# Two transformer layers on eight cores: GpSimd's fills, down products and the order of work around the change of layers

## What was changed

Six things are done. In layer 0 GpSimd forms the low part of chunk 7 ahead of one product of the attention (`weighted(1, 2)`); TensorE does the down products of chunk 9 ahead of the attention's addition and not behind the last gate and up products; and VectorE's product of chunk 11 stands ahead of the statistics. At the start of layer 1 the second half is normalised by ScalarE and VectorE, two token tiles each, with the square root ahead of the first eviction and the second eviction behind the normalisation. GpSimd's fills move: the zeros of the second query stack to the start of layer 1, the ones of the last key stack into expert chunks 3 and 4, and the addition of the output bias one chunk on. Three small copies and a multiplication on VectorE are written as `scalar_tensor_tensor` with the same values.

```diff
--- before.py
+++ after.py
@@ -68,7 +68,7 @@
         dve.tensor_tensor(work[:, 1, tokens], mean_e, mean_o, ALU.subtract).then_inc(done, 1)
         dve.tensor_tensor(work[:, 2, tokens], stats[:, tokens, 2], stats[:, tokens, 5], ALU.add).then_inc(done, 1)
         dve.wait_ge(done, 1)
-        dve.tensor_scalar(mean[:, tokens], work[:, 0, tokens], 0.5, None, ALU.mult).then_inc(done, 1)
+        dve.scalar_tensor_tensor(mean[:, tokens], work[:, 0, tokens], -0.5, work[:, 0, tokens], ALU.mult, ALU.add).then_inc(done, 1)
         dve.wait_ge(done, 2)
         dve.scalar_tensor_tensor(work[:, 3, tokens], work[:, 1, tokens], 0.25, work[:, 1, tokens], ALU.mult, ALU.mult).then_inc(done, 1)
         dve.wait_ge(done, 5)
@@ -466,8 +466,9 @@
         hidden_low(6)
         times(1, 2)
         times(1, 3)
+        hidden_low(7)
         weighted(1, 2)
-        for g in range(7, 2 * C0):
+        for g in range(8, 2 * C0):
             hidden_low(g)
             if g >= 2 * C0 - 4 and g < 2 * C0 - 1:
                 n = g - 2 * C0 + 4
@@ -631,11 +632,12 @@
         gate_or_up(0, 1, 1)
         for g in range(1, 2 * C0):
             if g == 2 * C0 - 1:
+                down_chunk(g - 2)
                 pe.wait_ge(attn_ok, KD)
                 pe.wait_ge(hid_ok, 2 * C0 - 1)
                 add_attention(0)
             gate_and_up(g)
-            if g >= 2:
+            if 2 <= g < 2 * C0 - 1:
                 down_chunk(g - 2)
             for c in range(KD):
                 if g in (1, 5):
@@ -1076,8 +1078,8 @@
         dve.wait_ge(x_ffn, TT // 2)
         add_to_x(0, (2, 3), x1_ok)
         dve.wait_ge(x1_ok, TT // 2)
+        product(11)
         statistics(0, rows_ok)
-        product(11)
         dve.wait_ge(rows_ok, TT)
         next_stats_of(dve)
         half = slice(0, TT)
@@ -1404,16 +1406,17 @@
 
     @block.gpsimd
     def _(pool):
-        def ones_of(g, last_done, value):
+        def ones_of(g, last_done, value, halves=(0, 1)):
 
             wait(pool, last_done, value)
-            for half in range(2):
+            for half in halves:
                 row = half * TILE + TILE // 2
                 pool.memset(k_stack[g][row:row + TILE // 2, :, :].bitcast(F32), 1.0).then_inc(ones_ok, 1)
                 pool.wait_ge(ones_ok, 2 * g + half + 1)
 
         pool.memset(q_stack[0][:].bitcast(F32), 0.0).then_inc(padding_ok, 1)
         ones_of(0, padding_ok, 1)
+        pool.memset(q_stack[1][:].bitcast(F32), 0.0).then_inc(padding_ok, 1)
         wait(pool, hi_ok, 4)
         pool.tensor_tensor(rt_lo[:], rt[:], rt_hi[:], ALU.subtract).then_inc(lo_ok, 1)
 
@@ -1463,11 +1466,9 @@
 
         gate_up_low(0)
         gate_up_low(1)
-        pool.memset(q_stack[1][:].bitcast(F32), 0.0).then_inc(padding_ok, 1)
-        ones_of(1, padding_ok, 2)
+        ones_of(1, w_lo_ok, 2)
         down_low(0)
         ones_of(2, d_lo_ok, 1)
-        ones_of(3, ones_ok, 6)
         down_low(1)
         for i in range(C1):
             if 0 < i < C1 - 1:
@@ -1480,7 +1481,9 @@
                 pool.memset(v_sb[:, :, :, HD:HD + 1], 1.0).then_inc(v_rest_ok, 1)
                 pool.memset(zeros[:], 0.0).then_inc(zeros_ok, 1)
                 pool.wait_ge(zeros_ok, 1)
-            if i == SHARED + 2:
+            if i in (SHARED + 1, SHARED + 2):
+                ones_of(3, hid_lo_ok, i + 1, (i - SHARED - 1,))
+            if i == SHARED + 3:
                 add_output_bias()
             if HU - 1 in first_maxima(i, (HU - 1 + SKIPPED) % PLACES):
                 split_maxima(0)
@@ -1838,19 +1841,19 @@
 
         for k in range(KD):
             turned_high(FIRST, k)
+        act.wait_ge(*last_stats_kept)
+        act.activation(small[:], var[:, TT:NT], ACT.Sqrt, bias=eps_col[:]).then_inc(root, 1)
         wait(act, rows_in, 3 * 16)
         high_part(0)
-        act.wait_ge(*last_stats_kept)
-        act.activation(small[:], var[:, TT:NT], ACT.Sqrt, bias=eps_col[:]).then_inc(root, 1)
-        high_part(1)
         wait(act, stat_step, 11)
-        for j in range(TT, NT):
+        for j in range(TT, TT + TT // 2):
             act.activation(x_tok[:, j - TT, :], x_sb[:, j, :], ACT.Identity, scale=rstd[:, j:j + 1],
                            bias=shift[:, j:j + 1]).then_inc(normed, 1)
+        high_part(1)
         act.activation(rt_hi[:], rt[:], ACT.Copy).then_inc(hi_ok, 1)
-        gate_up_high(0)
         for k in range(KD):
             turned_high(SECOND, k)
+        gate_up_high(0)
         gate_up_high(1)
         act.activation(ident_b[:], ident[:], ACT.Copy).then_inc(ident_ok, 1)
 
@@ -2007,10 +2010,10 @@
             for r in range(PART):
                 part = w_parts[:, :, r * LANE:r * LANE + NX]
                 if r < PART - 1:
-                    chain(dve.tensor_copy(part, w_rest[:]))
+                    chain(dve.scalar_tensor_tensor(part, w_rest[:], 1.0, w_rest[:], ALU.mult, ALU.max))
                     chain(dve.tensor_tensor(w_rest[:], w_rest[:], part, ALU.subtract))
                 else:
-                    dve.tensor_copy(part, w_rest[:]).then_inc(w_ready, 1)
+                    dve.scalar_tensor_tensor(part, w_rest[:], 1.0, w_rest[:], ALU.mult, ALU.max).then_inc(w_ready, 1)
 
         def whole_maxima(h):
             halves = half_max[:, h % 2, :].rearrange("p (n k) -> p n k", k=2)
@@ -2066,14 +2069,18 @@
         rows_of_second(range(TT, NT))
         dve.wait_ge(rows_ok, NT)
         last_stats_of(dve)
-        wait(dve, rows_in, 3 * 16)
-        low_part(0)
         half = slice(TT, NT)
         dve.wait_ge(root, 5)
         dve.reciprocal(rstd[:, half], small[:]).then_inc(stat_step, 1)
         dve.wait_ge(stat_step, 10)
         dve.scalar_tensor_tensor(shift[:, half], mean[:, half], -1.0, rstd[:, half], ALU.mult,
                                  ALU.mult).then_inc(stat_step, 1)
+        dve.wait_ge(stat_step, 11)
+        for j in range(TT + TT // 2, NT):
+            dve.scalar_tensor_tensor(x_tok[:, j - TT, :], x_sb[:, j, :], rstd[:, j:j + 1],
+                                     shift[:, j:j + 1].broadcast_to([P, D]), ALU.mult, ALU.add).then_inc(normed, 1)
+        wait(dve, rows_in, 3 * 16)
+        low_part(0)
         low_part(1)
         values(FIRST, 0)
         for k in range(KD):
```

## What the kernel has to compute

```python
def reference(x, ...):                      # x: 4 x 1024 x 256, float32
    xn = layernorm(x)
    x = x + L0_attn(xn) + L0_ffn(xn)
    xn = layernorm(x)
    return x + L1_attn(xn) + L1_ffn(xn)

def L0_attn(h):                             # h is normalised once more, with gain and bias
    q, k, v = h @ Wq.T + bq, h @ Wk.T + bk, h @ Wv.T + bv
    qw = exp((q @ Wqa.T + bqa) / 16);  qw = qw / cumsum(qw);  pq = cumsum(qw * q)
    m = pq * k
    kw = exp((m @ Wka.T + bka) / 16);  kw = kw / cumsum(kw);  pk = cumsum(kw * m)
    return pk * v

def L0_ffn(x):                              # 688 hidden features
    return (silu(x @ lut[gate_idx].T) * (x @ lut[up_idx].T)) @ lut[down_idx].T

def L1_attn(x):                             # 16 heads of 16
    return (softmax(q @ k.T / 4) @ v) @ w_o.T + b_o

def L1_ffn(x):                              # softmax router, best 2 of 8 within the best 2 of 4 groups
    routed = sum_n wmat[:, n] * ((silu(x @ gate_w[n].T) * (x @ up_w[n].T)) @ down_w[n].T)
    return routed + (silu(x @ sh_gate.T) * (x @ sh_up.T)) @ sh_down.T
```

## Where the time went without the edit

| What | Value |
|---|---|
| time, median of 3 runs | 353.85 us (353.14 to 354.20) |
| the profiled execution's own time | 356.86 us |
| its span on the slowest core | 355.1 us (cores: 348.2 to 355.1) |
| TensorE matmul busy | 313.1 us (88%) |
| VectorE busy | 259.8 us (73%) |
| ScalarE busy | 186.0 us (52%) |
| GpSimd busy | 131.7 us (37%) |

### One profiled run, no edit

One profiled execution on the slowest core, in us unless ns is written; L12 is line 12 of the kernel. 1 busy time (PEld: TensorE's weight loads), 2 busy tenths in 40 slices (PEclk: granted clock), 3 DMA queues, 4 the chain that ended last, 5 costly groups with the idle time before them and its releaser, 6 DMA issues.

```text
span 355.1 us, 5500 instructions; the slowest of 8 cores (348.2 to 355.1 us)
## 1 busy us (share of the span) xinstructions
PE 313.1 (88%) x1995; PEld 207.3 (58%) x1995; DVE 259.8 (73%) x407; ACT 186.0 (52%) x335; POOL 131.7 (37%) x120
## 2 busy tenths in 40 slices
PE   1967997896797979966999699999999999999995
PEld 0325664575576858965987578877774343333333
DVE  1998778899969497864828877777759999993013
ACT  3588665230374413325725433343258878877991
POOL 6000000798354283652986858655420000000000
PEclk9998899999999898998869999999999999999999
DMA  5954610196000000018528999200000000000001
GB/s 99 252 120 138 203 55 2 34 268 196 0 2 0 0 1 3 0 18 221 203 90 158 136 139 144 48 2 0 0 6 0 6 0 0 5 1 4 0 2 59
DMA packets 18756, 23.19 MB, mean 65 GB/s; under 512 B 3738, under 2 KB 14586, under 8 KB 18730
## 3 DMA queue, kind: packets, MB, share of 16 engines
q1 hardware_dynamic: 18730, 22.84, 28.4%
HBM read 18.46 MB, written 4.28 MB: 64 GB/s over the span
## 4 chain that ended last, share of the span: by engine, by line
PE 43%; DVE 6%; ACT 3%; DMA 2%; issue 2%; SPq 0%; DVEq 0%; ACTq 0%
PE ps L1646 9%; PE ps L1624 8%; PE ps L53 3%; PE ps L54 3%; PE ps L55 3%; PE ps L1543 3%; PE ps L1635 3%; DMA region<-in_b_o 2%; PE ps L1588 2%; PE ps L1592 2%; PE ps L1590 2%; ACT parts L1823 1%; DVE x_sb L2056 1%; DVE half_max L1935 1%; PE ps L1603 1%
## 5 line engine op out<-in xcount | busy, mean ns | idle before, releaser
L1823 ACT ACTIVATE parts<-ps 128x512 f32<-128x512 f32 x128 | 65.8, 608 | 11.6 <-PE ps L1624 11.3
L2025 DVE TENSOR_REDUCE half_max<-ps 128x1 f32<-128x512 f32 x86 | 53.1, 683 | 3.0 <-PE ps L1635 2.5
L1935 DVE TENSOR_REDUCE half_max<-ps 128x1 f32<-128x512 f32 x42 | 28.9, 689 | 15.5 <-PE ps L1543 15.5
L439 POOL TENSOR_TENSOR stage<-stage 128x512 f32<-128x512 f32 x8 | 14.0, 1758 | 61.3 <-DVE stage L887 61.3
L1646 PE MATMUL ps<-parts,v_sb 128*32 128x512 f32 x256 | 34.1, 604 | 0.4 <-ACT parts L1823 0.4
L491 PE MATMUL ps<-mask,table 128*32 128x464 bf16 (+2 forms) x432 | 27.7, 403 | 6.2 <-DVE mask L825 6.1
L825 DVE TENSOR_SCALAR mask<-region,entry 128x1856 bf16<-128x1856 bf16 (+2 forms) x36 | 26.6, 783 | 0.8 <-PE ps L491 0.5
L898 DVE RECIPROCAL stage<-stage 128x512 f32<-128x512 f32 x8 | 26.7, 3342 | 0.0
L1438 POOL TENSOR_TENSOR hid_parts<-qkv,hid_parts 128x512 fp32r<-128x512 f32 (+2 forms) x14 | 19.0, 1354 | 14.8 <-ACT hid_parts L1816 14.8
L53 PE MATMUL ps<-xt_hi,gu_hi 128*128 128x512 f32 (+2 forms) x56 | 24.3, 434 | 0.0
L432 POOL TENSOR_TENSOR hid_lo<-hid,hid_hi 116x512 fp32r<-116x512 f32 (+1 forms) x12 | 16.4, 1363 | 20.4 <-ACT hid_hi L737 20.4
(11 more groups left out here) (261 smaller groups left out, 824.8 us busy)
## 6 DMA issues: line engine op xcount, KB each, us to landing
k_stack<-k_parts SPq DMA_DIRECT2D x24, 128.0 KB, 9.5
k_parts<-parts SPq DMA_DIRECT2D x4, 512.0 KB, 5.8
region<-in_gate_w SPq DMA_DIRECT2D x2, 704.0 KB, 8.0
region<-in_up_w SPq DMA_DIRECT2D x2, 704.0 KB, 7.4
dn<-in_down_w SPq DMA_DIRECT2D x1, 1408.0 KB, 10.2
x_sb<-in_x SPq DMA_DIRECT2D x2, 512.0 KB, 7.8
q_parts<-parts SPq DMA_DIRECT2D x2, 512.0 KB, 3.1
region<-idx_rows SPq DMA_DIRECT2D x1, 976.0 KB, 7.7
```

Source lines behind the costliest of these rows:

```text
L1823: act.activation(prob_slot(t, j), ps[:, score_bank(HG * t + j), :], ACT.Exp, scale=1.0 / HD ** 0.5).then_inc(exp_ok, 1)
L1935: dve.tensor_reduce(half_max[:, u // HU, c:c + 1], misc, AX.X, ALU.max, negate=True).then_inc(first_reduced, 1)
L2025: dve.tensor_reduce(half_max[:, g % 2, c:c + 1], ps[:, bank_of("reduce", g * HU + u), :], AX.X, ALU.max, negate=True).then_inc(reduced, 1)
```

## A guess before measuring

The prediction took TensorE (88% busy) to bound the kernel. Its terms, 3.2 + 2.2 + 0.6 + 0.9 = 6.9 us, gave a forecast of 347.0 us, between 343.5 and 350.8, with faster at 0.92.

## On the chip

The kernel now needs 0.68% less time.

The changed kernel takes 350.94 us (median of 6 runs, 350.09 to 353.13) against 353.97 us before. The ratio is 0.9932, with a 95% interval of 0.9904 to 0.9961: faster by 0.4 to 1.0%, 3.0 us by the medians and 2.4 us by the ratio, where 6.9 us were forecast. One of the six runs of the kernel before was a slow one of 369.1 us: the median holds it, the ratios here leave such runs out, and without it the median before is 353.85 us. The profiled execution took 350.89 us, its spans 343.0 to 349.2 us.

A forecast was written before the change was run, and what follows sets the result against it.

The forecast's parts named there:

- The end of layer 0: GpSimd's low part of chunk 7 moved ahead removes TensorE's 2.27 us wait and the slow matmuls after it; 3.2 us counted.
- the down products put ahead of the attention's addition fill that time: End of layer 0: VectorE becomes the limit (scans end at 140.2 us), and these products use that time; within 3.2 us.
- The clock in layer 0: Matmuls after the 2.27 us wait run slower for some 3 us; without the gap about 1.5 us should return.
- The start of layer 1: Two tokens on VectorE and one eviction ahead let TensorE start about 2.2 us sooner; 0.6 us more for the clock.
- the landing stays in the way: Start of layer 1: the bias's landing still stands in the way, so 2.2 us is counted of TensorE's 2.91 us wait.
- the 0.6 us counted for the clock: Start of layer 1: a clock gain of 0.6 us, counted beside the 2.2 us of earlier start.
- The routing weights: TensorE waits 1.71 us for them; rewriting two casts (0.80 and 0.60 us) should take 0.9 us off.
- The fills: GpSimd's fills cost no TensorE time: 1.8 us in each of two 5.6 us chunks where GpSimd works 3.3.
- The rival: Fills hold up low parts in two chunks and late keys hold up the output weight: about 356 us; slower 0.03.

## Afterwards

### Why the prediction missed

It forecast the right direction, but 347.0 us, and 350.94 us was measured, just outside its range (343.5 to 350.8). Of its three gains two came and one did not.

**The end of layer 0, forecast at 3.2 us: gave nothing in the time, and this is the main cause of the shortfall.** Its term had three parts: TensorE's wait of 2.27 us for chunk 7's low part, the half clock behind it, and chunk 9's down products as a filling ahead of the attention's addition. With all three reorders of layer 0 undone and the rest of the change kept, the kernel took 350.69 us (ratio to before 0.9902, 0.9887 to 0.9916), no more than the changed kernel's 350.94 us (0.9932). The wait of 2.27 us that was pointed at did go, and so did the half clock behind it, so that the attention's addition begins 1.5 us sooner. What failed is the step "the down products put ahead of the attention's addition fill that time": it took their 1.45 us as saved behind the addition. They had been filling another wait there. Chunk 10's low part comes only at 147.3 us, because ScalarE writes chunk 10's high part behind chunk 11's activation, and that activation needs TensorE's own last gate products. Without chunk 9's products TensorE waits 1.25 us there, then 0.83 us for chunk 11. On the slowest core its waits for low parts sum to 3.0 us over this stretch, against 3.1 us before. With chunk 9's products alone put back, TensorE waits 2.54 us ahead of the addition and not behind it, the stretch from the addition to the layer's end is the same 12.0 us on five of eight cores, and the kernel took 350.09 us. With ScalarE's two operations swapped, the wait of 1.25 us went, the wait for chunk 11 grew from 0.83 to 1.54 us, and the kernel took 350.45 us.

**The clock in layer 0, forecast to return 1.5 us within those 3.2: it came back in one place and was partly lost in another.** Before, the stretch from the addition to the end took 11.96 us on all eight cores. After, it takes 12.0 us on five and 13.5 us on three, where the matmuls behind the new waits take 0.41 instead of 0.28 us. Between them cores with the same waits differ: the granted clock there was 0.50 on the slowest core and 1.00 on another. Layer 0 ends 0.9 us sooner on the mean of the cores of these two executions (154.7 to 153.8 us), and the metric is the slowest core. In four of the five profiled executions of kernels that keep chunk 7's low part ahead, the slowest core was one that fell to the half clock here. Over all runs the slowest core lies 2.7 us above the mean of the cores in the changed kernel, and 2.0 us with the three reorders of layer 0 undone. But the means themselves, 346.9 and 347.1 us, hardly differ, so where the 0.9 us go stays open in part. Two other things that spread the cores lie behind layer 0: the landing of the bias, and half clock on some cores between the router and the turning of its weights.

**The start of layer 1, forecast at 2.2 and 0.6 us: right as far as the noise lets one see.** With the old order put back there alone the kernel took 353.79 us, so the order is worth 2.85 us by the medians and 1.9 us by the ratios to before (0.9985 and 0.9932). The mechanism is shown: the second turning of tokens follows the landing of the bias by 1.8 us on every core, and by 4.1 us with the old order. That the landing stays in the way was right as well: it came 5.5 to 7.8 us behind layer 1's start on the eight cores. With the old order the stretch from the second turning to the router is 0.6 us longer (9.46 against 8.87 us), and in it seven of the eight cores have a granted clock below 1.00 instead of two, which fits the 0.6 us counted for the clock.

**The routing weights, forecast at 0.9 us: right in kind, too small.** With copies in place of the rewritten casts the kernel took 352.50 us, so they are worth 1.6 us by the medians and 0.7 us by the ratios (0.9953 and 0.9932), which are not clear of noise; in the traces the stretch from the router to the turning of its weights is 1.5 us shorter. The term took only the casts' excess (0.80 and 0.60 us against 0.19) and not that of the subtraction behind the second one, which took 1.20 us and ended with a subtraction of GpSimd's; in their place stands one conversion of 0.72 us. The chain of conversions fell from 3.1 to 1.6 us and TensorE's wait from 1.71 to 0.24 us.

**The fills, forecast to cost TensorE nothing: next to no cost is seen, though no run moved them alone.** From the turning of the weights to the first attention values, where two fills now lie, it took 71.27 us before and 71.11 us after, and from there to the end 87.3 and 87.6 us. The rival, slower at 356 us because of the fills and late loads, did not come about.

By the medians the single undoings sum to 4.2 us (2.85 + 1.56 - 0.25), against 3.0 us for the whole change; by the ratios they sum to 1.6 us (1.9 + 0.7 - 1.1), against 2.4 us. The difference changes its sign with the way of counting, so the runs show no part of the change's effect that is left over.

### What to carry to other kernels

Work that is moved ahead of a wait gains only if nothing waited behind its old place: list what was being hidden by it there, on the other engines' queues in their order, before counting its time. Follow the operand of the next matmul back through every queue (here TensorE, VectorE, ScalarE, GpSimd); an engine's early operation that waits for TensorE itself holds up the later one whose input has long been ready. And when the metric is the slowest of eight cores, a gain in the mean of a stage can be lost where its spread grows.

### What the runs showed of the hardware

Some small operations of VectorE last until an operation of GpSimd's ends. Written as a copy, a conversion of 128x32 values took 0.80 us and ended at 190.52 us, with GpSimd's last fill (0.19 us from 190.29). As `scalar_tensor_tensor` two conversions took 0.19 us each beside GpSimd's fills of 1.71 and 0.34 us, and the third took 0.72 us and ended with a subtraction of GpSimd's that reads (189.79 to 190.52 us). In the statistics of the second half the multiplication took 1.34 us beside a fill as `tensor_scalar` and 0.15 us as `scalar_tensor_tensor`, from the timelines before and after:

```profile
157.42 3.65 POOL L1412 MEMSET k_stack<- 32x2048 f32 x2
...
159.76 1.34 DVE L71 TENSOR_SCALAR mean<-stat_work 128x4 f32<-128x4 f32 x1
```

```profile
157.07 3.66 POOL L1414 MEMSET k_stack<- 32x2048 f32 x2
...
159.41 0.15 DVE L71 SCALAR_TENSOR_TENSOR mean<-stat_work 128x4 f32<-128x4 f32 x1
```

The Trainium skill, page "SBUF — State Buffer", section "Who interferes with whom", states that copies, casts and `tensor_scalar` can take the port pair that VectorE shares with GpSimd, and that a VectorE instruction with two SBUF inputs contends with a GpSimd instruction that reads SBUF and not with one that only writes it. These rows agree: 0.80 us for the copy beside fills, 0.19 and 0.15 us for `scalar_tensor_tensor` beside a fill, 0.72 us for it beside a subtraction.

The same program falls to half clock on some cores and not on others: the stretch behind the attention's addition took 12.0 or 13.5 us in one execution of the changed kernel, and 12.0, 13.6 or 14.9 us in one with chunk 9's down products put back behind that addition. Before the change, TensorE's one wait of 2.27 us for chunk 7's low part was followed by half clock on all eight cores (granted clock 0.50 from 134.4 to 137.6 us on the slowest). The three waits ahead of the fall were 0.87, 1.25 and 0.83 us on the slowest core, and core 4, with 0.87, 1.25 and 0.83 us too, did not fall there. The Trainium skill, page "TensorE: Matmul & The Clock Gate", Part 1, states that the clock gate has a half-rate and a full-rate state, and that the same kernel differs from run to run in how many of its matmuls run at the lower. These stretches agree as to the two states (granted clock 0.50 or 1.00), and what they show besides is that the cores of one execution differ.
